# Start of the feed-forward stages: two slots, two PSUM banks, and another order of loads

### What is the reference?

```python
# x: 4 x 1024 x 512, float32; D = 512, D_FF = 2048, 16 heads
x = L0(x)      # adapter of a chosen expert, residual, layer norm
x = L1(x)      # rotation of pairs
def L2(src):   # attention with a bias and a mask, then feed-forward
    ...
    x = x + (ctx @ Wo + bo)
    h = _ln(x) * g2 + beta2
    ff = _gelu2(h @ W1 + b1) @ W2 + b2
    return x + ff
def L3(x):     # causal attention, then feed-forward, gated
    ...
    attn_out = ctx @ Wo + bo
    x1 = x + attn_out
    h2 = layernorm(x1, gamma2, beta2)
    ff = gelu(h2 @ W1 + b1) @ W2 + b2
    x2 = x1 + ff
    g = gate_score[:, None, None]
    return x + g * (x2 - x)
```

### What does the change do?

Attended tiles get two slots in SBUF instead of one, and the raw tile shares its memory with its low part. The output projection alternates between PSUM banks 6 and 7. The splits of the attended tiles stand at steps 1, 2, 5 and 8 instead of 1, 4, 7 and 10, and a slot's load waits for the product of the tile two before. Wo is loaded in two halves. SyncE issues, at the start of a stage: tile 0, Wo, tile 1, the rows, the constants, weight group 1; with tile 2 group 2; with tile 3 groups 3 and 4. Before, group 1 went with tile 2, group 2 with tile 3, and groups 3 and 4 during the first block. The engines wait for the constants where they first use them; GpSimd waits at its start as before. The memory set aside for dynamic DMA is made smaller, in the builder's call.

```diff
--- before.py
+++ after.py
@@ -1911,14 +1911,13 @@
                       (("wo", [P, DC, D]), ("w1", [P, DC, F]), ("w2", [P, FC, D])))
         chunks = lambda name: ins[pre + name].rearrange("(c p) n -> p c n", p=P)
 
-        groups = [[(chunks("Wo"), *(part[:, :, :] for part in wo), 1.0)]]
+        groups = [[(chunks("Wo")[:, at:at + 2, :], *(part[:, at:at + 2, :] for part in wo), 1.0) for at in (0, 2)]]
         for g in range(FC // 4):
             inner_at, outer_at = slice(4 * P * g, 4 * P * (g + 1)), slice(4 * g, 4 * (g + 1))
             groups.append([(chunks("W1")[:, :, inner_at], *(part[:, :, inner_at] for part in w1), 1.0),
                            (chunks("W2")[:, outer_at, :], *(part[:, outer_at, :] for part in w2), 1.0)])
         weights = Weights(self, groups)
-        ctx_t = sb("ctx_t", [P, DC, P])
-        ctx_h, ctx_l = sb("ctx_h", [P, DC, P], F32R), sb("ctx_l", [P, DC, P], F32R)
+        ctx_h, ctx_l, ctx_t = self.split_tensor(memory, f"ff_ctx{layer}", [P, 2, DC, P])
         xt_h, xt_l = sb("xt_h", [P, DC, TB], F32R), sb("xt_l", [P, DC, TB], F32R)
 
         rows = sb("rows", [P, 2, TT, D])
@@ -1931,7 +1930,7 @@
         stats, moments = sb("stats", [P, TT, 6]), sb("moments", [P, TT, 2])
         deviation, rstd = sb("deviation", [P, TT]), sb("rstd", [P, TT])
         ungated_made = sem("ungated_made") if final else None
-        ctx_in, rows_in = sem("ctx_in"), [sem(f"rows_in{i}") for i in range(2)]
+        ctx_in, rows_in = [sem(f"ctx_in{i}") for i in range(2)], [sem(f"rows_in{i}") for i in range(2)]
         ctx_high, ctx_low = sem("ctx_high"), sem("ctx_low")
         out_done, out_taken = sem("out_done"), sem("out_taken")
         rows_biased = None if final else sem("rows_biased")
@@ -1954,8 +1953,9 @@
         if final:
             constants.append((gate[:, :], ins["gate"].partition_broadcast(P)))
         constants_in, constants_all = self.constants_by(len(constants))
-        INNER, TURN, OUTPUT = (4, 5), (6, 7), 7
+        INNER, TURN, OUTPUT = (4, 5), (6, 7), (6, 7)
         AFTER = FC
+        SPLIT = (1, 2, 5, 8)
 
         with nc.Block() as block:
 
@@ -1999,30 +1999,35 @@
                                  ).then_inc(rows_in[half], DMA)
 
                 def load_ctx(sp, n, b, half, t):
-                    need(sp, ctx_low, n * TT + t)
+                    need(sp, out_done, n * TT + t - 1)
                     at = TB * half + P * t
-                    sp.dma_start(ctx_t[:, :, :], self.attended[layer][bass.ds(b * D, D), at:at + P]
-                                 .rearrange("(c p) t -> p c t", p=P)).then_inc(ctx_in, DMA)
+                    sp.dma_start(ctx_t[:, t % 2, :, :], self.attended[layer][bass.ds(b * D, D), at:at + P]
+                                 .rearrange("(c p) t -> p c t", p=P)).then_inc(ctx_in[t % 2], DMA)
 
                 def ahead(sp, n, b, half, f):
+                    first = isinstance(n, int) and n == 0
                     if f == 0:
                         load_ctx(sp, n, b, half, 0)
-                        if isinstance(n, int) and n == 0:
+                        if first:
                             weights.load(sp, 0)
+                        load_ctx(sp, n, b, half, 1)
+                        load_rows(sp, n, b, half)
+                        if first:
                             for dst, src in constants:
                                 sp.dma_start(dst, src).then_inc(constants_in, DMA)
-                        load_rows(sp, n, b, half)
-                    if f in (1, 4, 7):
+                            weights.load(sp, 1)
+                    if f in (4, 7):
                         load_ctx(sp, n, b, half, (f + 2) // 3)
-                        if isinstance(n, int) and n == 0 and f > 1:
-                            weights.load(sp, f // 3)
+                        if first:
+                            for g in ((2,) if f == 4 else (3, 4)):
+                                weights.load(sp, g)
 
                 def end(sp, n, b, half):
                     for t in range(TT):
                         sp.wait_ge(finished, n * TT + t + 1)
                         sp.dma_start(target[bass.ds(n * TB + P * t, P), :], rows[:, half, t, :]).then_inc(stored, DMA)
 
-                schedule(sp, ahead, lambda *a: None, end, splits=lambda g: weights.load(sp, g) if g > 2 else None)
+                schedule(sp, ahead, lambda *a: None, end)
                 sp.wait_ge(stored, DMA * TT * NB)
 
             @block.tensor
@@ -2054,11 +2059,11 @@
                     if isinstance(n, int) and n == 0 and t == 0:
                         pe.wait_ge(weights.split, weights.until(0))
                     pe.wait_ge(ctx_low, n * TT + t + 1)
-                    need(pe, out_taken, n * TT + t)
+                    need(pe, out_taken, n * TT + t - 1)
                     if t == 0:
                         need(pe, affine_made, n * DC)
                     for c in range(DC):
-                        mm = product(pe, psum[:, OUTPUT, :], (ctx_h[:, c, :], ctx_l[:, c, :]),
+                        mm = product(pe, psum[:, OUTPUT[t % 2], :], (ctx_h[:, t % 2, c, :], ctx_l[:, t % 2, c, :]),
                                      (wo[0][:, c, :], wo[1][:, c, :]), c == 0, c == DC - 1)
                     mm.then_inc(out_done, 1)
 
@@ -2107,15 +2112,17 @@
                                    ).then_inc(act_made, 1)
 
                 def ahead(act, n, b, half, f):
-                    if f in (1, 4, 7, 10):
-                        t = (f - 1) // 3
-                        act.wait_ge(ctx_in, DMA * (n * TT + t + 1))
-                        need(act, out_done, n * TT + t)
-                        act.activation(ctx_h[:, :, :], ctx_t[:, :, :], ACT.Copy).then_inc(ctx_high, 1)
+                    if f in SPLIT:
+                        t = SPLIT.index(f)
+                        act.wait_ge(ctx_in[t % 2], DMA * (n * TT // 2 + t // 2 + 1))
+                        need(act, out_done, n * TT + t - 1)
+                        act.activation(ctx_h[:, t % 2, :, :], ctx_t[:, t % 2, :, :], ACT.Copy).then_inc(ctx_high, 1)
                     if f == 13:
                         act.wait_ge(variance_ready, n + 1)
                         act.activation(deviation[:, :], deviation[:, :], ACT.Sqrt).then_inc(deviation_ready, 1)
                     if f == AFTER:
+                        if isinstance(n, int) and n == 0:
+                            act.wait_ge(constants_in, constants_all)
                         for c in range(DC):
                             act.wait_ge(turned, n * DC + c + 1)
 
@@ -2125,7 +2132,6 @@
                             act.activation(act_full[:, c % 2, :], psum[:, TURN[c % 2], :], ACT.Identity,
                                            bias=beta[:, c:c + 1], scale=gamma[:, c:c + 1]).then_inc(affine_made, 1)
 
-                act.wait_ge(constants_in, constants_all)
                 schedule(act, ahead, step, splits=lambda g: weights.high_parts(act, g))
 
             @block.gpsimd
@@ -2179,9 +2185,14 @@
                         need(dve, turned, n * DC)
                     if final:
                         if t == 0:
+                            if isinstance(n, int) and n == 0:
+                                dve.wait_ge(constants_in, constants_all)
+                                dve.tensor_scalar(ungated[:, :], gate[:, :], -1.0, 1.0, ALU.mult, ALU.add
+                                                  ).then_inc(ungated_made, 1)
+                                dve.wait_ge(ungated_made, 1)
                             dve.wait_ge(rows_in[half], DMA * (b + 1))
 
-                        dve.tensor_tensor(own, psum[:, OUTPUT, :], bo[:, :], ALU.add).then_inc(out_taken, 1)
+                        dve.tensor_tensor(own, psum[:, OUTPUT[t % 2], :], bo[:, :], ALU.add).then_inc(out_taken, 1)
                         dve.wait_ge(out_taken, n * TT + t + 1)
                         link(dve.scalar_tensor_tensor(out=row, in0=own, scalar=gate[:, bass.ds(b, 1)], in1=row,
                                                       op0=ALU.mult, op1=ALU.add))
@@ -2192,7 +2203,7 @@
                         link(dve.bn_stats(stats[:, t, :], own))
                     else:
                         dve.wait_ge(rows_biased, n * TT + t + 1)
-                        dve.tensor_tensor(row, psum[:, OUTPUT, :], row, ALU.add).then_inc(out_taken, 1)
+                        dve.tensor_tensor(row, psum[:, OUTPUT[t % 2], :], row, ALU.add).then_inc(out_taken, 1)
                         dve.wait_ge(out_taken, n * TT + t + 1)
                         link(dve.bn_stats(stats[:, t, :], row))
                     apart(dve)
@@ -2200,11 +2211,11 @@
                     assert chain.count == LINKS // TT
 
                 def ahead(dve, n, b, half, f):
-                    if f in (1, 4, 7, 10):
-                        t = (f - 1) // 3
+                    if f in SPLIT:
+                        t = SPLIT.index(f)
                         dve.wait_ge(ctx_high, n * TT + t + 1)
```

(10 more changed lines are left out.)

### Where does the old version spend its time?

One profiled execution on the slowest core, in us unless ns is written; L12 is line 12 of the kernel. 1 busy time (PEld: TensorE's weight loads), 2 busy tenths in 40 slices (PEclk: granted clock), 3 DMA queues, 4 the chain that ended last, 5 costly groups with the idle time before them and its releaser, 6 DMA issues. The chain is left out here.

```text
span 4533.1 us, 79945 instructions
## 1 busy us (share of the span) xinstructions
PE 4041.6 (89%) x25192; PEld 3025.7 (67%) x25192; DVE 2639.7 (58%) x5400; ACT 2085.9 (46%) x3805; POOL 1727.4 (38%) x1570
## 2 busy tenths in 40 slices
PE   2677879999999996999999798898889959999999
PEld 1565656666666665788888676655555647888887
DVE  6777658888888884333333233287878844333332
ACT  2222258888788872211221122288878832111111
POOL 3112158988888872222222100055545511111111
PEclk6888899999999998999999899899999979999999
DMA  3455699999999963100010177632323231000000
GB/s 128 167 196 203 214 338 342 329 337 335 319 329 340 327 239 116 40 28 29 29 36 30 61 261 269 247 113 96 137 96 137 99 107 51 29 31 31 28 28 19
DMA packets 388225, 713.33 MB, mean 157 GB/s; under 512 B 32260, under 2 KB 184324, under 8 KB 387720
## 3 DMA queue, kind: packets, MB, share of 16 engines
q1 hardware_dynamic: 387848, 708.80, 44.3%
HBM read 515.73 MB, written 192.95 MB: 156 GB/s over the span
## 5 line engine op out<-in xcount | busy, mean ns | idle before, releaser
L772 POOL TENSOR_TENSOR bias<-bias,mask 128x1024 f32<-128x1024 f32 x384 | 812.8, 2152 | 6.5 <-DMA bias<-bias 4.2
L2169 DVE TENSOR_TENSOR ff_act_l<-ff_act_full,ff_act_h 128x512 fp32r<-128x512 f32 x256 | 220.3, 861 | 992.7 <-POOL ff_act_h L2137 992.7
L2105 ACT ACTIVATE ff_act_full<-psum,ff_b 128x512 f32<-128x512 f32 x256 | 176.3, 689 | 1242.9 <-PE psum L92 1242.9
L665 DVE CUSTOM_DVE_ANT_0 shifted<-psum,bias 128x1024 f32<-128x1024 f32 x512 | 620.6, 1212 | 60.1 <-PE psum L597 46.5
L2137 POOL TENSOR_SCALAR ff_act_h<-ff_act_full 128x512 fp32r<-128x512 f32 x256 | 166.0, 649 | 1263.7 <-ACT ff_act_full L2105 1263.7
L719 ACT ACTIVATE weights<-shifted,least 128x1024 f32<-128x1024 f32 x512 | 589.9, 1152 | 88.3 <-DVE least L665 81.5
L607 PE MATMUL psum<-ident,weights 128*128 128x128 f32 x4096 | 557.9, 279 | 8.4 <-issue 5.2
L607 PEld LDWEIGHTS psum<-ident,weights 128*128 128x128 f32 x4096 | 445.6, 141 | 162.9 <-issue 138.1
L1236 POOL TENSOR_SCALAR normal<-weights,inverse 128x896 f32<-128x896 f32 (+7 forms) x512 | 380.7, 747 | 337.9 <-DVE inverse L1157 234.5
L1182 ACT ACTIVATE weights<-shifted,least 128x896 f32<-128x896 f32 (+7 forms) x512 | 397.0, 776 | 97.0 <-DVE least L1138 82.9
L1138 DVE CUSTOM_DVE_ANT_0 shifted<-psum,ahead 128x896 f32<-128x896 f32 (+7 forms) x512 | 381.6, 746 | 68.8 <-PE psum L1057 39.6
(11 more groups left out here) (215 smaller groups left out, 7225.0 us busy)
## 6 DMA issues: line engine op xcount, KB each, us to landing
bias<-bias SPq DMA_DIRECT2D x512, 512.0 KB, 5.9
k_stack<-k_stack_rows SPq DMA_DIRECT2D x128, 512.0 KB, 7.1
q_stack_rows<-out_h SPq DMA_DIRECT2D x128, 256.0 KB, 2.5
q_stack_rows<-out_l SPq DMA_DIRECT2D x128, 256.0 KB, 2.6
k_stack_rows<-out_h SPq DMA_DIRECT2D x128, 256.0 KB, 2.5
k_stack_rows<-out_l SPq DMA_DIRECT2D x128, 256.0 KB, 2.6
q_pair<-q_stack_rows SPq DMA_DIRECT2D x64, 512.0 KB, 6.4
q_stack<-q_stack_rows SPq DMA_DIRECT2D x64, 512.0 KB, 6.8
```

Source lines behind the costliest of these rows:

```text
L665: dve.tensor_tensor_reduce(out=shifted[:, u % 2, :], in0=psum[:, bank:bank + 2, :].rearrange("p b n -> p (b n)"), in1=bias[:, u % RING, :] ...
L772: pool.tensor_tensor(bias[:, u % RING, :], bias[:, u % RING, :], mask[:, tile, :], ALU.add).then_inc(summed, 1)
```

### What were the times without the change?

| | us |
|---|---|
| median of 3 runs | 4541.96 |
| lowest and highest | 4533.09, 4544.65 |
| the profiled execution | 4534.91 |
| its span in the profile | 4533.1 |
| TensorE matmul busy in the span | 4041.6 (89%) |
| VectorE busy | 2639.7 (58%) |
| ScalarE busy | 2085.9 (46%) |

### Did it help?

The edit saved 1.0% of the run time.

| | before | after |
|---|---|---|
| median, us | 4543.31 | 4490.59 |
| lowest and highest, 4 runs each | 4533.09, 4549.42 | 4489.03, 4498.79 |
| profiled execution, us | 4534.91 | 4489.92 |
| its span, us | 4533.1 | 4488.1 |

The ratio is 0.9895, with a 95% interval of 0.988 to 0.9909: the change makes the kernel about 1% faster, some 48 us. The two medians lie 52.7 us apart, the two profiled spans 45.0. In the profiles TensorE is busy for 3.6 us less (4038.0 against 4041.6 us), so most of what went is waiting.

What follows compares the result with a forecast made beforehand. The prediction took the feed-forward stages as bound by TensorE in steady state, with waits at their starts. Its terms, 22.3 + 17.6 + 5 = 45 us (1.0%), gave 4497 us, range 4480 to 4514.

Steps and rivals of the forecast that it cites:

- The gaps between the four tiles: Start of both feed-forward stages: TensorE's waits between attended tiles, 7.6 and 14.7 us, all go, saving 22.3 us.
- the bank: Second stage, between tiles: the split waits 7.74 us for the bank's product; TensorE sits idle 4.88 us.
- the VectorE chain of one tile: Between attended tiles: the next product runs during this chain, about 4.8 us a tile, no longer than a product at low clock.
- a loss of a few us: Stage starts: late tiles behind 2 MB weight loads may take back a few us.
- the way to a slower kernel: Both stages: weight groups issued at once delay attended tiles and next rows some 6 us each, ending near 4560 us; slower 0.02.
- Weight group 4: Both stages: loaded in the prologue it is in time, removing TensorE waits of 9.7 and up to 7.9 us, 17.6 us.
- The start of the stage: ScalarE's first split of Wo, freed from the constants and pipelined in halves: 2 to 3 us a stage, 5 in all.
- a few more: Stage starts: the clock may give a few more us, since idle stretches go with half clock; not in the sum.
- The wait for the normalised rows: Start of both stages: TensorE's waits of 10.8 and 8.4 us for these rows stay.

### Why was the prediction right, and where a step was off?

The forecast was 4497 us, 45 us faster, from three terms. The change took the kernel from 4543.31 to 4490.59 us, a ratio of 0.9895. The cause of the gain is that TensorE stands idle for less time at the starts of the two feed-forward stages, and then runs at a higher clock. These starts are 21.5 and 27.3 us shorter by the trace: about 39 us of the 48.8 are idle time, 9.6 are busy time for the same products. The rest of both stages, from the first finished rows to the last store, kept its 694 and 693 us. The main part comes from the two slots for the attended tile. With one slot, one bank and the old steps of the splits put back alone, the ratio was 0.994. With the slots, banks and steps kept and the weight groups back in their old places it was 0.9892, the whole gain. With both put back it was 0.9978.

**The gaps between the four tiles, forecast 22.3 us, measured 18.2.** The mechanism was right: with one slot a tile's load, split, product and VectorE chain follow each other. ScalarE waited for the product because it writes the slot that the product reads; the prediction put this wait down to the bank. The stretch from the first output product to the first inner product fell from 40.1 to 35.1 us and from 53.3 to 40.1. The step counted all gaps as gone, and that was off: the waits between the tiles fell from 22.3 to 9.2 us (4.1 and 5.1 stayed), 13.1 us less. The other 5 us of the 18.2 are a higher clock, which the term did not have. The stretch in both stages, before and after (length, then busy time of PE, PEld, DVE, ACT and POOL with counts, granted clock, DMA share, GB/s):

```profile
1717.91:1758.06 40.15, 20.94 (x65) 15.03 (x65) 17.68 (x27) 11.67 (x12) 6.34 (x7) 0.71 0.45 157
3668.61:3721.91 53.30, 24.71 (x64) 18.02 (x64) 26.70 (x39) 11.67 (x12) 2.88 (x4) 0.63 0.34 118
1708.91:1744.00 35.09, 19.27 (x65) 14.19 (x65) 17.27 (x27) 11.05 (x11) 8.00 (x8) 0.74 0.86 302
3647.43:3687.51 40.08, 20.95 (x65) 15.30 (x65) 26.45 (x40) 11.05 (x11) 2.95 (x4) 0.67 0.76 266
```

TensorE runs the same products, 64 or 65 matrix instructions by the trace, in 1.7 and 3.8 us less busy time.

Two things kept the 9.2 us. The first is the wait ahead of the third tile, 2.2 and 2.3 us. The prediction let the VectorE chain of one tile hide behind a product at the low clock, about 5 us. But the second tile's product, which now follows the first one without a gap, runs at a granted clock of 1.00 and takes 2.9 us. In the second stage VectorE goes from the end of the first product through its chain to the third tile's low part without a pause, 5.0 us. In the first stage, where the chain is shorter, the third tile's load is the limit, which can go out only when the first product has freed the slot.

The second is a queue effect ahead of the fourth tile, 1.9 and 2.7 us: it is issued behind the 2 MB of weight group 2. In the changed kernel ScalarE stood 5.71 and 6.98 us before its split. Here are the issues of the first stage, in the changed kernel:

```profile
1714.03 0.37 SPq L2004 DMA_DIRECT2D ff_ctx_raw<-attended  x1
1714.44 1.06 SPq L119 DMA_DIRECT2D ff_w_raw<-L_W  x2
1716.78 0.37 SPq L2004 DMA_DIRECT2D ff_ctx_raw<-attended  x1
```

and what ScalarE did with these two tiles:

```profile
1717.50 0.63 ACT L2119 ACTIVATE ff_ctx_h<-ff_ctx_raw 128x512 fp32r<-128x512 f32 x1 [9.74 <-DMA ff_ctx_raw<-attended]
1723.84 0.63 ACT L2119 ACTIVATE ff_ctx_h<-ff_ctx_raw 128x512 fp32r<-128x512 f32 x1 [5.71 <-DMA ff_ctx_raw<-attended]
```

The third tile can be split 3.5 us after its issue, with the end of group 1 still ahead of it; the fourth, with the whole of group 2 ahead of it, 7.1 us after. With group 2 issued after both tiles the wait ahead of the fourth product was 0 and 0.1 us and the stretch 4.8 and 3.6 us shorter. The Trainium skill, page "DMA: Bandwidth & Descriptors", section "Queues, rings and completion order", says that each DMA engine takes the descriptors of a queue in the order of its ring. This trace agrees, with 7.1 against 3.5 us for the small transfer behind the large one. The prediction had named this effect as a loss of a few us and, with 6 us for each of several transfers, as the way to a slower kernel; it is real, but of the fourth tile alone, which landed 3.6 us later for it.

The second bank mattered little: with two slots and one bank the ratio was 0.9889 and the stretch 38.5 and 39.3 us, with 6.0 and 6.6 us of waits between the tiles instead of 4.1 and 5.1.

**Weight group 4, forecast 17.6 us, measured 21.8.** From the first inner product to the first finished rows the stages took 114.0 and 115.4 us before and 102.6 and 105.0 after. The idle time of 9.7 and 7.9 us was read rightly. In the kernel before, ScalarE waits for the load of the group, and TensorE for what comes behind the group's split:

```profile
1818.12 3.71 ACT L129 ACTIVATE ff_w_h<-ff_w_raw 128x2048 fp32r<-128x2048 f32 x2 [13.32 <-DMA ff_w_raw<-L_W]
1826.86 0.79 PE L90 MATMUL psum<-ff_w_h,ff_act_h 128*128 128x512 f32 x1 [9.70 <-DVE ff_act_l L2169]
```

What was left out of the number is the clock. Three stretches of the kernel before, in the first stage, in the columns of the stretches above:

```profile
1808.00:1818.00 10.00, 9.16 (x41) 7.25 (x39) 0.59 (x1) 0.00 (x0) 0.04 (x1) 1.00 0.67 236
1818.00:1828.00 10.00, 1.14 (x3) 0.95 (x4) 6.92 (x5) 4.86 (x4) 4.69 (x3) 0.58 0.01 2
1828.00:1838.00 10.00, 10.00 (x42) 8.19 (x41) 2.78 (x6) 1.21 (x2) 0.62 (x1) 0.91 0.00 0
```

The granted clock falls to 0.58, most of the stretch at 1.2 GHz, the lower of its two levels (the upper is 2.4), while TensorE stands, and in the next stretch it is 0.91: 42 matrix instructions instead of 46 in 10 us. After the change it is 1.00 in every stretch of 10 us from the second one behind the first inner product on. The 21.8 us are 17.6 of idle time and about 4 of busy time for the same 451 matrix instructions in each stage (103.9 and 106.1 us before, 102.2 and 103.6 after), which goes with this.

The account of this term was incomplete in one respect. It credited the early load of the group with removing the wait. With one slot and one bank put back and the groups early, no wait came back, so the early load suffices; but it is not needed. The old place of the load, late in the first block, was harmful only because SyncE's queue stood there behind the load of an attended tile that waited for the one slot. With the groups back in their old places and the slots kept, group 4 went out 38 us after the first inner product instead of 51, no wait came back, and the ratio was 0.9892. With both undone the waits were back at 8.5 and 6.3 us, and the ratio was 0.9978. So no saving of the early groups is seen beside the slots; they save 0.38% where there is one slot.

**The start of the stage, forecast 5 us, measured 8.6.** The first output product comes 5.1 and 3.5 us earlier. ScalarE starts on Wo 6.3 and 6.5 us after the first issue of the stage instead of 9.5 and 9.1. From there to the product it takes 4.2 us instead of 6.1 and 5.1; Wo in halves is the likely reason, but no run undoes the halves alone. The wait for the constants was the larger part. In the trace of the kernel before, Wo lands 5.3 and 5.6 us after its issue, and ScalarE starts on it 3.7 and 3.1 us later than that, when the last constant has landed. Put back alone in the new order, where the constants stand behind the rows, this wait cost 10.0 and 6.9 us at this place, and the ratio rose to 0.9926. Part of the 8.6 us is the luck of one execution: with the same issues up to Wo, the kernels with the groups late or group 2 behind the tiles came to this product 0.2 to 1.6 us later in each stage, and gained 7.0 and 5.5 us.

The errors, 4 us too much and 4 and 4 too little, left the sum of 45 us close to the 48.8 of the trace. That it came so close is in part luck: the idle time that went is about 39 us, and the 9.6 us of busy time that went with the clock, which the prediction named as "a few more" and did not count, more than filled the difference. The wait for the normalised rows, 8.4 and 10.8 us, stayed at 8.5 and 10.9, as was said.

### What carries over to other kernels?

A queue that issues in order carries the wait of each load to all loads behind it. Before a late load is moved, look at what stands before it: here a second slot for a small tile brought a 2 MB weight group 13 us forward without touching it. Two parts of a change that remove the same wait do not add, so undo them one at a time and together before giving each its share; and try small tiles that are needed soon ahead of large ones that are not, which shortened the start of the stages here by 4.8 and 3.6 us, though the times of the whole kernel do not tell the two orders apart. A product that is to hide other work may run faster once the gaps before it are gone.

### What did the runs show of the hardware?

A tile of 256 KB landed 2.9 us after its issue when nothing stood ahead of it in the queue (second stage of the kernel before). It could be used 3.5 us after its issue behind the end of a 2 MB load, and 7.1 us after it behind a whole one in the same queue. The twelve matrix instructions of an output product took 5.0 to 5.3 us at a granted clock of 0.54 to 0.56 (second stage of the kernel before), and 2.9 us at 1.00 (second tile of both stages after). A pause of TensorE of 9.7 and one of 7.9 us cost about 1.7 and 2.5 us more than the pause, with the granted clock at 0.58 and 0.68 in the 10 us around it and at 0.91 and 0.81 in the 10 us after.
